# Local attention's constant buffers set once, its rotary tables and first shifted batch made by GpSimd during the feed-forward

## The chip, the cores and the metric

The kernel runs on one core of one Trainium2 chip. The metric is the device time of one execution in microseconds (us), as the median of several runs; a profiled execution gives the trace. The engines are named as in the profile: PE is TensorE (with PEld for its weight loads), DVE is VectorE, ACT is ScalarE, POOL is GpSimd and SP is SyncE, which here only issues transfers.

## What is computed

The program is a chain of four blocks, each a cross attention and a feed-forward on activations of 8 batches x 256 tokens x 128 features. The change touches the feed-forward of the third block only, which is itself a small transformer of six layers:

```python
for i in range(DEPTH):                       # DEPTH = 6
    x = attn_layer(shift_tokens(x), Wqkv[i], q_scale[i], k_scale[i], Wo[i]) + x
    x = ffn_layer(shift_tokens(x), ln_g[i], ln_b[i], W1[i], b1[i], W2[i], b2[i]) + x

def shift_tokens(t):                         # second half of the features comes from the token before
    a, s = jnp.split(t, 2, -1)
    s = jnp.pad(s, ((0, 0), (1, 0), (0, 0)))[:, :-1]
    return jnp.concatenate([a, s], -1)

def attn_layer(x, Wqkv, qs, ksc, Wo):        # 16 heads of 64
    q, k, v = split(x @ Wqkv)
    q = l2norm(q) * qs
    k = l2norm(k) * ksc
    q = q * cos * scale + rotate_half(q) * sin * scale
    k = k * cos * inv + rotate_half(k) * sin * inv
    out = local_attention(q, k, v)           # windows of 32 tokens, each sees itself and the one before
    return out @ Wo
```

## The kernel before

The activations lie in SBUF all the time, features on the partitions, as `C.XT` (128 x 2048: 8 batches of 256 tokens). `l2_ffn` first runs `first_weights`, which loads what layer 0 needs, and then per layer the stage `local_attention` and the stage `feed_forward`. Layers 0 to 4 are one loop of the program (`nc.Fori`), so the end of each of their feed-forwards is followed by a jump back to the start of the loop's code; layer 5 is a copy of the code behind the loop. There are thus six starts of the attention: layer 0 behind `first_weights`, layers 1 to 4 behind a jump back, layer 5 behind the loop's exit without a jump.

Every stage is written out by hand, one instruction stream per engine, with semaphores between them. `run_stage` ends each with POOL clearing the stage's semaphores and a barrier of all engines (L57 in the profile). No engine starts the next stage before all have come to the end of this one.

The attention works on 16 units of 128 tokens (two per batch). For each unit PE multiplies the shifted activations `xs` with `Wqkv` (L1775, six rounds of 512 columns), ACT copies each round out of PSUM and squares it (L2024, L2025), DVE sums the squares (L1897) and multiplies by the rotary table `TA` (L1900), and POOL does the other rotary half with `TB` (L1998, L2003, L2006). Scores, softmax, values and projection follow, spread over the engines.

`xs` has room for two batches. `shift(b)` on DVE (L1889, L1890) fills it for batch b: the lower 64 partitions as they are, the upper 64 one token later. PE's first round of each batch waits for `xs_ready`.

Ahead of that, DVE begins each attention with a prologue (L1873 to L1879): it zeroes the first column of `xs`, puts ones into the last column of `VV`, zeroes `VP`, fills the constant `lnb`, and makes the tables `TA` and `TB` as products of the constant `base` with the layer's `scl` and `scw`. Then come `shift(0)` and, since nothing lies between, `shift(1)`. POOL zeroes a part of `kT` (L1990) and waits for the tables; ACT loads its function table (L2010) and waits for `lnb`.

In the feed-forward POOL has one instruction: it scales `W1` (L2317). SP meanwhile loads the next layer's `Wqkv`, `Wo`, `scl` and `scw` (ten transfers, `load_attention`). DVE adds the result to `C.XT` in four pieces of 512 tokens (L2279, `residual(0)` to `residual(3)`), the first of which covers batch 0.

Of the kernel before, what the change touches and what calls it, by code (L numbers as in the profile page):

```python
# [7 lines left out]
ALU = mybir.AluOpType  # L8
# [6 lines left out]
P = 128  # L15
B, S, E = 8, 256, 128
# [1610 lines left out]
ATTENTION_LOADS = 10  # L1627
# [14 lines left out]


def first_weights(nc, C, L):

    def body(loaded, cleared, made):
# [15 lines left out]
    run_stage(nc, ["loaded", "cleared", "made"], body)  # L1662


LDEPTH, LH, LD, WIN = 6, 16, 64, 32
# [4 lines left out]
SH = 20  # L1670
# [4 lines left out]
def local_attention(nc, C, L, layer):  # L1675

    def body(ffn_loaded, tables, zeroed, xs_ready, p_full, t_full, qk_kept, v_kept0, v_kept1, qT_kept0, qT_kept1, kT_kept0, kT_kept1, t1_ready, swapped, t2_ready, n2_summed, n2_ready, root_ready, k_norm, k_scaled,
             s_ready, nm_ready, x_ready, t_ready, pt_kept, o_ready, o_kept, w_full, w_free, v_moved, own_d, own_a):
        with ExitStack() as s:
            sb = sbuf(nc, s)  # L1680
            TA = sb("TA", [P, 2, 2, LD])
            TB = sb("TB", [P, 2, 2, LD])
            lnb = sb("lnb", [P, 1])
            xs = sb("xs", [P, 2, S])
            qk = sb("qk", [P, 2, LH, LD])
# [6 lines left out]
            kT = sb("kTl", [P, 2, 8, KW])  # L1692
            VV = sb("VV", [P, 3, LH, LD + 1])
            VP = sb("VP", [P, 4, 4, LD + 1])
            nm = sb("nml", [P, 2, 4])
# [26 lines left out]
            def _(sp):  # L1722
# [7 lines left out]
                for k, name in enumerate(("b2", "ln_g", "ln_b")):  # L1730
                    sp.dma_start(L.cols[:, k:k + 1], one(name).rearrange("o p -> p o")).then_inc(ffn_loaded, 16)
                sp.wait_ge(zeroed, 1)
                for b in range(B):
# [10 lines left out]
            def _(pe):  # L1744
# [19 lines left out]
                def front(slot, n):  # L1764
# [6 lines left out]
                    if kind == "P":  # L1771
                        if r == ROUNDS[0] and u % 2 == 0:
                            pe.wait_ge(xs_ready, u // 2 + 1)
                        w = (r % 2) * INNER + (r // 2) * CH if r < 4 else 2 * INNER + (r - 4) * CH
                        nc.tensor.matmul(F[:, :], xs[:, u // 2 % 2, u % 2 * P:(u % 2 + 1) * P], Wqkv[:, w:w + CH], start=True, stop=True).then_inc(p_full, 1)  # L1775
                    else:
                        qk_kind, half = r % 2, r // 2
                        if qk_kind == 0:
                            pe.wait_ge(t2_ready, 2 * u + half + 1)
                        else:  # L1780
                            pe.wait_ge(k_scaled, 2 * u + half + 1)
                        for g in range(4):
# [89 lines left out]
            def _(dve):  # L1872
                nc.vector.memset(xs[64:P, :, 0:1], 0.0)  # L1873
                nc.vector.memset(VV[:, :, :, LD:LD + 1], 1.0)
                nc.vector.memset(VP[:, :, :, :], 0.0).then_inc(zeroed, 1)
                nc.vector.memset(lnb[:, :], 0.5 * SH * float(np.log(2.0))).then_inc(zeroed, 1)
                for p in range(2):
                    nc.vector.tensor_tensor(TA[:, p, :, :], base[:, 0, p, :, :], scl[:, :, :], ALU.mult)
                    last = nc.vector.tensor_tensor(TB[:, p, :, :], base[:, 1, p, :, :], scw[:, :, :], ALU.mult)  # L1879
                last.then_inc(tables, 1)  # L1880
                dve.wait_ge(tables, 1)
                st = Steps(dve, own_d)
# [84 lines left out]

                shift(0)
                for u in SLOTS:
# [19 lines left out]
            def _(pool):  # L1989
                nc.gpsimd.memset(kT[:, 0, :, 0:WIN], 0.0)  # L1990
                pool.wait_ge(tables, 1)
                H2 = LD // 2
# [16 lines left out]
            def _(act):  # L2009
                nc.scalar.preload_act_table_set(LN_EXP)  # L2010
                act.wait_ge(zeroed, 2)
                st = Steps(act, own_a)
# [87 lines left out]
                for u in SLOTS:  # L2100
# [19 lines left out]
                    root(u + 2, 1)  # L2120
    run_stage(nc, ["ffn_loaded", "tables", "zeroed", "xs_ready", "p_full", "t_full", "qk_kept", "v_kept0", "v_kept1", "qT_kept0", "qT_kept1", "kT_kept0", "kT_kept1", "t1_ready", "swapped", "t2_ready", "n2_summed", "n2_ready", "root_ready",
                   "k_norm", "k_scaled", "s_ready", "nm_ready", "x_ready", "t_ready", "pt_kept", "o_ready", "o_kept", "w_full", "w_free", "v_moved", "own_d", "own_a"], body)


def feed_forward(nc, C, L, layer_after):
# [241 lines left out]
    run_stage(nc, ["loaded", "xc_full", "centred", "squared", "var_ready", "offset", "logs", "y_ready", "y_squared", "v_scaled", "halved", "stepped", "root_ready", "spread_d", "spread_a", "root_spread", "scaled", "w_scaled", "b_full", "b_moved", "g_ready", "a_ready",  # L2367
                   "gelu_ready", "h_ready", "o_full", "added"], body)


def l2_ffn(nc, C):
    L = Core()
    with ExitStack() as s:
        sb = sbuf(nc, s)
        L.Wqkv, L.Wo = sb("Wqkv", [P, 3 * INNER]), sb("Wo", [P, 8, P])
        L.W1, L.W2, L.b1, L.cols = sb("W1", [P, 2 * FI]), sb("W2", [P, 3, P]), sb("b1", [P, 2, 3]), sb("cols", [P, 3])
        L.centre = sb("centre", [P, 2, P])
        L.X0 = sb("X0", [P, TOK])
        keep_input(nc, C, L.X0)
# [381 lines left out]
```

## Time and profile before

| | us |
|---|---|
| median of 3 runs (lowest, highest) | 4250.62 (4245.55, 4254.56) |
| the profiled execution's own time | 4259.72 |
| its span in the trace | 4257.9 |

| engine | busy us | share of the span | instructions |
|---|---|---|---|
| PE | 3499.6 | 82% | 23434 |
| PEld | 2217.2 | 52% | 23434 |
| DVE | 2771.7 | 65% | 8753 |
| ACT | 2172.2 | 51% | 5082 |
| POOL | 1377.1 | 32% | 1050 |

The span is the time from the first to the last instruction in the trace, and the profiled execution's own time is 1.8 us above it. Shares are means over the whole program of four blocks; the six layers of the third block take about 2420 us of it, from 1024.7 us on. The trace gives for each instruction its start, its duration and, in brackets, how long its engine had been idle and what ended that.

### The profile page before, as it was taken

How to read it: one execution, taken by the hardware profiler on the slowest of the kernel's cores; microseconds unless marked ns; L12 is line 12 of the kernel's file. 1: busy time of each engine (PE TensorE's matmuls, PEld its weight loads, DVE VectorE, ACT ScalarE, POOL GpSimd, SP SyncE). 2: the span in 40 equal slices, each digit the busy share in tenths (PEclk: the TensorE clock that was granted, in tenths of full speed). 3: DMA queues.
4: the chain of work that ended last, by engine and by line, in shares of the span. 5: the costliest groups of instructions: out<-in, count | busy, mean ns of one | idle time of the engine just before them, and what ended most of it. 6: DMA issues, size and time to landing. Idle time of an engine off the chain costs nothing. (4 is left out here: it accounts for less than half of the span.)

```text
span 4257.9 us, 70168 instructions
## 1 busy us (share of the span) xinstructions
PE 3499.6 (82%) x23434; PEld 2217.2 (52%) x23434; DVE 2771.7 (65%) x8753; ACT 2172.2 (51%) x5082; POOL 1377.1 (32%) x1050
## 2 busy tenths in 40 slices
PE   4834872486999899989998998999899967966888
PEld 3712331133776477647755774677467733433455
DVE  4675658565886688678848874887588645546533
ACT  1022321244886588668847884787488622323321
POOL 0210000002664366356616651665266400000000
PEclk6855986687999999999999999999999978986889
DMA  0004200321000000000000001000000003103100
GB/s 21 1 6 79 34 7 0 61 34 32 4 5 22 10 5 4 25 9 4 5 23 9 5 5 28 4 4 5 28 4 5 4 35 47 17 7 81 23 20 10
DMA packets 132936, 77.77 MB, mean 18 GB/s; under 512 B 56010, under 2 KB 124632, under 8 KB 132572
## 3 DMA queue, kind: packets, MB, share of 16 engines
q1 hardware_dynamic: 132572, 73.21, 8.8%
q8 instruction: 192, 3.15, 0.3%
q14 instruction: 172, 1.41, 0.1%
HBM read 52.35 MB, written 13.64 MB: 15 GB/s over the span
## 5 line engine op out<-in xcount | busy, mean ns | idle before, releaser
L1775 PE MATMUL psum<-Wqkv,xs 128*128 128x512 f32 x1152 | 626.4, 631 | 84.9 <-DVE xs L1890 53.6
L1998 POOL TENSOR_TENSOR t<-qk,TB 128x512 f32<-128x512 f32 x384 | 572.1, 1511 | 57.7 <-ACT sqk L2025 57.7
L1948 DVE CUSTOM_DVE_ANT_0 sml<-psum,win,nrq 128x160 f32<-128x160 f32 (+1 forms) x1536 | 471.7, 362 | 173.9 <-PE psum L1799 170.8
L2077 ACT ACTIVATE el<-sml,nml 128x160 f32<-128x160 f32 (+1 forms) x1536 | 510.0, 408 | 53.2 <-DVE nml L1948 51.5
L2003 POOL TENSOR_TENSOR t<-t,t 128x1024 f32<-128x1024 f32 x192 | 458.0, 2385 | 15.1
L1195 ACT ACTIVATE PT<-psum 128x1024 f32<-128x1024 f32 (+1 forms) x256 | 245.5, 969 | 404.1 <-PE psum L1038 224.4
L2006 POOL TENSOR_TENSOR t<-t,rt 128x512 f32<-128x512 f32 x192 | 202.8, 1056 | 654.4 <-DVE rt L1913 653.9
L1821 PEld LDWEIGHTS psum<-VV,pO 128*128 128x128 f32 x3072 | 379.2, 192 | 61.3 <-issue 37.3
L1821 PE MATMUL psum<-VV,pO 128*128 128x65 f32 x3072 | 389.0, 270 | 10.4 <-ACT pO L2092 6.1
L1001 PE MATMUL psum<-KS,QS 48*128 48x256 bf16 (+2 forms) x1024 | 195.6, 308 | 186.6 <-DMA KS<-qk_parts 89.9
L1799 PE MATMUL psum<-kTl,qTl 64*128 64x160 f32 (+1 forms) x3072 | 293.7, 310 | 0.0
L1799 PEld LDWEIGHTS psum<-kTl,qTl 64*128 64x128 f32 x3072 | 210.6, 186 | 135.6 <-issue 125.6
L2024 ACT ACTIVATE qk<-psum 128x512 f32<-128x512 f32 x384 | 228.9, 596 | 90.7 <-PE psum L1775 90.6
L1775 PEld LDWEIGHTS psum<-Wqkv,xs 128*128 128x128 f32 x1152 | 182.8, 198 | 154.1 <-DVE xs L1890 58.5
L2092 ACT ACTIVATE pO<-psum 128x512 f32<-128x512 f32 x384 | 229.3, 597 | 58.3 <-PE psum L1807 58.3
L1900 DVE TENSOR_TENSOR t<-qk,TA 128x1024 f32<-128x1024 f32 x192 | 256.0, 1333 | 0.0
L1807 PE MATMUL psum<-ident,el 128*128 128x128 f32 x1536 | 238.9, 278 | 19.5 <-ACT eP L2080 10.3
L1897 DVE TENSOR_REDUCE n<-sqk 128x16 f32<-128x1024 f32 x192 | 233.0, 1214 | 31.7 <-ACT sqk L2025 31.7
L1784 PE MATMUL psum<-ident,t 128*128 128x128 f32 x1536 | 250.2, 287 | 1.5 <-ACT sqk L2025 1.0
L1807 PEld LDWEIGHTS psum<-ident,el 128*128 128x128 f32 x1536 | 179.7, 141 | 132.4 <-issue 92.9
L1001 PEld LDWEIGHTS psum<-KS,QS 48*128 48x128 bf16 (+1 forms) x1024 | 54.9, 99 | 342.0 <-issue 186.5
L2025 ACT ACTIVATE sqk<-psum 128x512 f32<-128x512 f32 x384 | 229.5, 598 | 0.0
(510 smaller groups left out, 6612.7 us busy)
## 6 DMA issues: line engine op xcount, KB each, us to landing
qk_parts<-parts SPq DMA_DIRECT2D x24, 512.0 KB, 2.6
QS<-qk_parts SPq DMA_DIRECT2D x384, 32.0 KB
KS<-qk_parts SPq DMA_DIRECT2D x384, 32.0 KB
Wqkv<-in_L_ffn_Wqkv_dram SPq DMA_DIRECT2D x18, 512.0 KB, 4.6
VP<-VV SPq DMA_DIRECT2D x192, 32.5 KB, 1.9
Wo<-in_L_ffn_Wo_dram SPq DMA_DIRECT2D x6, 512.0 KB, 6.3
mi<-in_mask_Bx1xSxS_ik_dram SPq DMA_DIRECT2D x1, 2048.0 KB, 8.7
WV<-in_L_ffn_expert_wv_dram SPq DMA_DIRECT2D x4, 512.0 KB, 6.1
```

Of the source, the lines that this page charges most:

```text
L1001: mm = nc.tensor.matmul(bankA[x][:, t * S:t * S + keys], QS[r, n % NP, g, t * P:(t + 1) * P], KS[r, n % NP, g, 0:keys], start=True, stop=T ...
L1195: nc.scalar.activation(PT[:, sl % 4, :, 0:SPAN], bankB[sl % 2][:, :, 0:SPAN], ACT.Exp, scale=A.scale).then_inc(p_ready, 1)
L1775: nc.tensor.matmul(F[:, :], xs[:, u // 2 % 2, u % 2 * P:(u % 2 + 1) * P], Wqkv[:, w:w + CH], start=True, stop=True).then_inc(p_full, 1)
L1784: mm = nc.tensor.transpose(F[:, g * P:(g + 1) * P], t1[:, u % 2, qk_kind, h:h + 2, :].rearrange("p h d -> p (h d)"), C.ident[:, :])
L1799: mm = nc.tensor.matmul(SC[c % 2][:, hh, x * W:(x + 1) * W], qT[r, p, 2 * c + x, :], kT[r, p, 2 * c + x, k0:KW], start=(x == 0), stop=True ...
L1807: mm = nc.tensor.transpose(SC[c % 2][:, 0, k * P:(k + 1) * P], e[:, c % 2, k, WIN:KW], C.ident[:, :])
L1821: mm = nc.tensor.matmul(bankO[:, k * (LD + 1):(k + 1) * (LD + 1)], pO[:, c % 2, k, :], VV[:, u % 3, 4 * c + k, :], start=(k == 0), stop=(u ...
L1900: nc.vector.tensor_tensor(t1[:, u % 2, :, H, :], qk[:, :, H, :], TA[:, u % 2, :, :].unsqueeze(2).to_broadcast([P, 2, HH, LD]), ALU.mult).t ...
L1948: last = nc.vector.tensor_tensor_reduce(sm[:, c % 2, k, 0:W], SC[c % 2][:, hh, x * W:(x + 1) * W], win[:, u % 2, 0, KW - W:KW], nrq8[:, u ...
L1998: nc.gpsimd.tensor_tensor(t2[:, :, H, d * H2:(d + 1) * H2], qk[:, :, H, (1 - d) * H2:(2 - d) * H2], TB[:, u % 2, :, d * H2:(d + 1) * H2].u ...
L2003: nc.gpsimd.tensor_tensor(t, t, t2[:, :, H, :], ALU.add).then_inc(t2_ready, 1)
L2077: last = nc.scalar.activation(e[:, c % 2, k, KW - W:KW], sm[:, c % 2, k, 0:W], ACT.Exp, scale=-1.0, bias=nm[:, c % 2, k:k + 1])
```

## The change

- The buffers `xs`, `TA`, `TB`, `lnb`, `VV` and `VP` are no longer allocated in each attention but once in `l2_ffn`.
- The three constant fills (ones in `VV`, zeros in `VP`, `lnb`) go from the start of each attention to `first_weights`, where DVE does them once. The zero column of `xs` is set there by POOL, once. POOL's fill of `kT` is dropped.
- The tables and the first shifted batch are made by POOL: for layer 0 in `first_weights` (the tables after the transfers have landed), for layers 1 to 5 in the feed-forward before, the tables after the ten transfers and the shift after `residual(0)`.
- The semaphores `tables` and `zeroed` are dropped with their waits; PE no longer waits for `xs_ready` at the first batch.

```diff
+def shift_first_batch(nc, C, L, prepared, done):
+
+    nc.gpsimd.tensor_copy(L.xs[0:64, 0, :], C.XT[0:64, 0:S]).then_inc(prepared, 1)
+    nc.gpsimd.wait_ge(prepared, done + 1)
+    nc.gpsimd.tensor_copy(L.xs[64:P, 0, 1:S], C.XT[64:P, 0:S - 1]).then_inc(prepared, 1)
+
+
+def scale_tables(nc, L, prepared):
+
+    for p in range(2):
+        nc.gpsimd.tensor_tensor(L.TA[:, p, :, :], L.base[:, 0, p, :, :], L.scl[:, :, :], ALU.mult).then_inc(prepared, 1)
+        nc.gpsimd.tensor_tensor(L.TB[:, p, :, :], L.base[:, 1, p, :, :], L.scw[:, :, :], ALU.mult).then_inc(prepared, 1)
...
 def first_weights(nc, C, L):
...
+                nc.vector.memset(L.VV[:, :, :, LD:LD + 1], 1.0)
+                nc.vector.memset(L.lnb[:, :], 0.5 * SH * float(np.log(2.0)))
+                nc.vector.memset(L.VP[:, :, :, :], 0.0)
+
+            @block.gpsimd
+            def _(pool):
+                nc.gpsimd.memset(L.xs[64:P, :, 0:1], 0.0).then_inc(prepared, 1)
+                pool.wait_ge(prepared, 1)
+                shift_first_batch(nc, C, L, prepared, 1)
+                pool.wait_ge(prepared, 3)
+                pool.wait_ge(loaded, 16 * (2 + ATTENTION_LOADS))
+                scale_tables(nc, L, prepared)
...
 def local_attention(nc, C, L, layer):
...
-                        if r == ROUNDS[0] and u % 2 == 0:
-                            pe.wait_ge(xs_ready, u // 2 + 1)
+                        if r == ROUNDS[0] and u % 2 == 0 and u > 0:
+                            pe.wait_ge(xs_ready, u // 2)
...
             @block.vector
             def _(dve):
-                nc.vector.memset(xs[64:P, :, 0:1], 0.0)
-                nc.vector.memset(VV[:, :, :, LD:LD + 1], 1.0)
-                nc.vector.memset(VP[:, :, :, :], 0.0).then_inc(zeroed, 1)
-                nc.vector.memset(lnb[:, :], 0.5 * SH * float(np.log(2.0))).then_inc(zeroed, 1)
-                for p in range(2):
-                    nc.vector.tensor_tensor(TA[:, p, :, :], base[:, 0, p, :, :], scl[:, :, :], ALU.mult)
-                    last = nc.vector.tensor_tensor(TB[:, p, :, :], base[:, 1, p, :, :], scw[:, :, :], ALU.mult)
-                last.then_inc(tables, 1)
-                dve.wait_ge(tables, 1)
...
-                shift(0)
...
             @block.gpsimd
             def _(pool):
-                nc.gpsimd.memset(kT[:, 0, :, 0:WIN], 0.0)
-                pool.wait_ge(tables, 1)
...
             @block.scalar
             def _(act):
                 nc.scalar.preload_act_table_set(LN_EXP)
-                act.wait_ge(zeroed, 2)
...
 def feed_forward(nc, C, L, layer_after):
...
             @block.gpsimd
             def _(pool):
                 nc.gpsimd.tensor_scalar(W1[:, :], L.W1[:, :], L.cols[:, 1:2], None, ALU.mult).then_inc(w_scaled, 1)
+                if layer_after is not None:
+                    pool.wait_ge(loaded, 16 * ATTENTION_LOADS)
+                    scale_tables(nc, L, prepared)
+                    pool.wait_ge(added, 1)
+                    pool.wait_ge(prepared, 4)
+                    shift_first_batch(nc, C, L, prepared, 4)
```

How the instructions stand on DVE at the start of an attention (L1871 is the start of DVE's stream there), before:

```order
1203 L1871 UNCONDITIONAL_BRANCH
1204 L1873 MEMSET xs 64x2
1205 L1874 MEMSET VV 128x48
1206 L1875 MEMSET VP 128x1040
1207 L1876 MEMSET lnb 128x1
1208 L1878 TENSOR_TENSOR TA<-base,scl 128x128
1209 L1879 TENSOR_TENSOR TB<-base,scw 128x128
1210 L1878 TENSOR_TENSOR TA<-base,scl 128x128
1211 L1879 TENSOR_TENSOR TB<-base,scw 128x128
1212 L1889 COPY xs<-XT 64x256
1213 L1890 COPY xs<-XT 64x255
```

The same place in the changed kernel, where L1891 is the start of DVE's stream and L1900 and L1901 are `shift(1)`:

```order
1206 L1891 UNCONDITIONAL_BRANCH
1207 L1900 COPY xs<-XT 64x256
1208 L1901 COPY xs<-XT 64x255
1209 L1908 TENSOR_REDUCE n_9239<-sqk 128x16
1210 L1911 TENSOR_TENSOR t_9237<-qk,TA 128x2x512
```

Ten instructions ahead of `shift(1)` are gone: four fills, four tables and the two copies of `shift(0)`.

POOL's stream from the feed-forward to the next attention, before (L55 belongs to the barrier, L2388 is the loop's jump back):

```order
262 L2315 UNCONDITIONAL_BRANCH
263 L2317 TENSOR_SCALAR W1g<-W_8897,cols 128x682
264 L2132 UNCONDITIONAL_BRANCH
265 L55 ISA x2
266 L2388 REGISTER_ALU
267 L2388 COMPARE_AND_BRANCH
268 L1988 UNCONDITIONAL_BRANCH
269 L1990 MEMSET kTl 128x8x32
270 L1998 TENSOR_TENSOR t_14880<-qk,TB 128x2x8x32 x2
```

The same stretch in the changed kernel:

```order
271 L2322 UNCONDITIONAL_BRANCH
272 L2324 TENSOR_SCALAR W1g<-W_8897,cols 128x682
273 L1654 TENSOR_TENSOR TA<-base,scl 128x128
274 L1655 TENSOR_TENSOR TB<-base,scw 128x128
275 L1654 TENSOR_TENSOR TA<-base,scl 128x128
276 L1655 TENSOR_TENSOR TB<-base,scw 128x128
277 L1646 COPY xs<-XT 64x256
278 L1648 COPY xs<-XT 64x255
279 L2139 UNCONDITIONAL_BRANCH
280 L55 ISA x2
281 L2403 REGISTER_ALU
282 L2403 COMPARE_AND_BRANCH
```

Six instructions now stand between the scaling of `W1` and the barrier, and the fill of `kT` is gone behind it.

## Rows read from the trace of the kernel before

**Rows 1.** Costliest groups: PE's QKV rounds (busy, mean ns | idle before, releaser)

```profile
L1775 PE MATMUL psum<-Wqkv,xs 128*128 128x512 f32 x1152 | 626.4, 631 | 84.9 <-DVE xs L1890 53.6
```

**Rows 2.** Timeline of layer 1's start (start us, us, engine, line, instruction [idle before])

```profile
1426.92 0.75 DVE L2279 SCALAR_TENSOR_TENSOR XT<-psum,cols,XT 128x512 f32<-128x512 f32 x1 [1.76 <-PE psum L2192]
1428.81 0.31 POOL L1990 MEMSET kTl<- 128x256 f32 x1 [49.78 <-POOLq L57]
...
1431.84 1.28 ACT L2010 ACT_TABLE_LOAD   x1 [7.68 <-issue]
...
1432.29 0.06 DVE L1873 MEMSET xs<- 64x2 f32 x1 [4.62 <-issue]
...
1435.10 4.65 PE L1775 MATMUL psum<-Wqkv,xs 128*128 128x512 f32 x6 [8.22 <-DVE xs L1890]
...
1437.28 0.60 ACT L2024 ACTIVATE qk<-psum 128x512 f32<-128x512 f32 x1 [4.15 <-PE psum L1775]
...
1440.04 1.22 DVE L1897 TENSOR_REDUCE n<-sqk 128x16 f32<-128x1024 f32 x1 [4.37 <-ACT sqk L2025]
```

**Rows 3.** Timeline, PE's first multiplication of layers 2, 3 and 4

```profile
1837.72 4.72 PE L1775 MATMUL psum<-Wqkv,xs 128*128 128x512 f32 x6 [8.04 <-DVE xs L1890]
...
2239.85 9.24 PE L1775 MATMUL psum<-Wqkv,xs 128*128 128x512 f32 x14 [7.50 <-DVE xs L1890]
...
2645.89 6.08 PE L1775 MATMUL psum<-Wqkv,xs 128*128 128x512 f32 x8 [7.57 <-DVE xs L1890]
```

**Rows 4.** The page's queues: packets, MB, share of 16 engines

```profile
q8 instruction: 192, 3.15, 0.3%
```

**Rows 5.** DMA queues in 0.1 us from 1432.4, 1432.7, 1836.1, 2238.5, 2644.5 us

```profile
q14 instruction: 1, 0.01, 30.9%
...
q8 instruction: 1, 0.02, 83.1%
...
q8 instruction: 1, 0.02, 67.5%
...
q8 instruction: 1, 0.02, 59.9%
...
q8 instruction: 1, 0.02, 59.7%
```

**Rows 6.** Timeline of layer 5's start

```profile
3046.73 1.28 ACT L2010 ACT_TABLE_LOAD   x1 [4.42 <-PEq L57]
...
3049.65 4.54 PE L1775 MATMUL psum<-Wqkv,xs 128*128 128x512 f32 x6 [4.63 <-DVE xs L1890]
...
3051.65 0.60 ACT L2024 ACTIVATE qk<-psum 128x512 f32<-128x512 f32 x1 [3.64 <-PE psum L1775]
```

**Rows 7.** Stretch at layer 5's start: us, busy PE PEld DVE ACT POOL, PEclk, DMA

```profile
3046.70:3049.80 3.10, 0.15 (x1) 0.15 (x2) 2.65 (x11) 1.28 (x1) 0.31 (x1) 1.00 0.50 137
```

**Rows 8.** Timeline of layer 0's start

```profile
1024.73 0.06 DVE L1873 MEMSET xs<- 64x2 f32 x1 [12.13 <-PEq L57]
...
1027.67 6.12 PE L1775 MATMUL psum<-Wqkv,xs 128*128 128x512 f32 x8 [17.62 <-DVE xs L1890]
```

**Rows 9.** Groups of POOL, forms apart: two products of tensors

```profile
L139 POOL TENSOR_TENSOR xc<-xc,y 128x512 f32<-128x512 f32 x8 | 11.6, 1463 | 68.8 <-ACT y L153 68.8
...
L1172 POOL TENSOR_TENSOR nr<-nr,nm 128x32 f32<-128x32 f32 x32 | 7.8, 245 | 2.6
```

**Rows 10.** Timeline of layer 0's feed-forward: last load issued, first piece added

```profile
1382.58 0.38 SPq L1641 DMA_DIRECT2D scw<-in_L_ffn_k_scale_dram  x1
...
1407.16 0.75 DVE L2279 SCALAR_TENSOR_TENSOR XT<-psum,cols,XT 128x512 f32<-128x512 f32 x1 [1.76 <-PE psum L2192]
```

**Rows 11.** Waits of SP, 1376 to 1430 us (total, times, longest)

```profile
SPq L2132 <- DMA scw<-in_L_ffn_k_scale_dram: 4.7, 1, 4.7
```

**Rows 12.** Two lines of DVE (ns min/median/max, first and last start, forms)

```profile
L1902 DVE TENSOR_SCALAR n<-n x192: 160/1226/2329, 1035.0 to 3357.0; 128x16 f32<-128x16 f32 x192
...
L2274 DVE SCALAR_TENSOR_TENSOR hbg<-psum,b1s,ge x72: 743/748/752, 1397.5 to 3441.7; 128x512 f32<-128x512 f32 x48, 85x512 f32<-85x512 f32 x24
```

More of the change, by code:

```diff
@@ L1641, in load_attention, with body @@
         sp.dma_start(L.scw[:, n, H2:LD], v[:, 0:H2].to_broadcast([P, H2])).then_inc(loaded, 16)
+def shift_first_batch(nc, C, L, prepared, done):
[6 more added lines that the diff above has]
+        nc.gpsimd.tensor_tensor(L.TB[:, p, :, :], L.base[:, 1, p, :, :], L.scw[:, :, :], ALU.mult).then_inc(prepared, 1)
 def first_weights(nc, C, L):
-    def body(loaded, cleared, made):
+    def body(loaded, cleared, made, prepared):
         with nc.Block() as block:
@@ L1661, in _ @@
                     nc.vector.tensor_tensor(L.centre[rows, k, :], C.ident[rows, :], C.mean_w[rows, :], ALU.subtract).then_inc(made, 1)
-    run_stage(nc, ["loaded", "cleared", "made"], body)
+                nc.vector.memset(L.VV[:, :, :, LD:LD + 1], 1.0)
[9 more added lines that the diff above has]
+                scale_tables(nc, L, prepared)
+    run_stage(nc, ["loaded", "cleared", "made", "prepared"], body)
 LDEPTH, LH, LD, WIN = 6, 16, 64, 32
@@ L1675, in local_attention, with body @@
 def local_attention(nc, C, L, layer):
-    def body(ffn_loaded, tables, zeroed, xs_ready, p_full, t_full, qk_kept, v_kept0, v_kept1, qT_kept0, qT_kept1, kT_kept0, kT_kept1, t1_ready, swapped, t2_ready, n2_summed, n2_ready, root_ready, k_norm, k_scaled,
+    def body(ffn_loaded, xs_ready, p_full, t_full, qk_kept, v_kept0, v_kept1, qT_kept0, qT_kept1, kT_kept0, kT_kept1, t1_ready, swapped, t2_ready, n2_summed, n2_ready, root_ready, k_norm, k_scaled,
              s_ready, nm_ready, x_ready, t_ready, pt_kept, o_ready, o_kept, w_full, w_free, v_moved, own_d, own_a):
@@ L1680, in body @@
             sb = sbuf(nc, s)
[L1681 to L1684, printed above, removed]
+            TA, TB, lnb, xs, VV, VP = L.TA, L.TB, L.lnb, L.xs, L.VV, L.VP
             qk = sb("qk", [P, 2, LH, LD])
@@ L1692, in body @@
             kT = sb("kTl", [P, 2, 8, KW])
-            VV = sb("VV", [P, 3, LH, LD + 1])
-            VP = sb("VP", [P, 4, 4, LD + 1])
             nm = sb("nml", [P, 2, 4])
@@ L1731, in _ @@
                     sp.dma_start(L.cols[:, k:k + 1], one(name).rearrange("o p -> p o")).then_inc(ffn_loaded, 16)
-                sp.wait_ge(zeroed, 1)
                 for b in range(B):
@@ L2120, in _ @@
                     root(u + 2, 1)
-    run_stage(nc, ["ffn_loaded", "tables", "zeroed", "xs_ready", "p_full", "t_full", "qk_kept", "v_kept0", "v_kept1", "qT_kept0", "qT_kept1", "kT_kept0", "kT_kept1", "t1_ready", "swapped", "t2_ready", "n2_summed", "n2_ready", "root_ready",
+    run_stage(nc, ["ffn_loaded", "xs_ready", "p_full", "t_full", "qk_kept", "v_kept0", "v_kept1", "qT_kept0", "qT_kept1", "kT_kept0", "kT_kept1", "t1_ready", "swapped", "t2_ready", "n2_summed", "n2_ready", "root_ready",
                    "k_norm", "k_scaled", "s_ready", "nm_ready", "x_ready", "t_ready", "pt_kept", "o_ready", "o_kept", "w_full", "w_free", "v_moved", "own_d", "own_a"], body)
@@ L2129, in feed_forward, with body @@
     NT2 = NT // 2
-    def body(loaded, xc_full, centred, squared, var_ready, offset, logs, y_ready, y_squared, v_scaled, halved, stepped, root_ready, spread_d, spread_a, root_spread, scaled, w_scaled, b_full, b_moved, g_ready, a_ready, gelu_ready, h_ready, o_full, added):
+    def body(loaded, prepared, xc_full, centred, squared, var_ready, offset, logs, y_ready, y_squared, v_scaled, halved, stepped, root_ready, spread_d, spread_a, root_spread, scaled, w_scaled, b_full, b_moved, g_ready, a_ready, gelu_ready, h_ready, o_full, added):
         with ExitStack() as s:
@@ L2366, in _ @@
                         gelu(q, t)
-    run_stage(nc, ["loaded", "xc_full", "centred", "squared", "var_ready", "offset", "logs", "y_ready", "y_squared", "v_scaled", "halved", "stepped", "root_ready", "spread_d", "spread_a", "root_spread", "scaled", "w_scaled", "b_full", "b_moved", "g_ready", "a_ready",
+    run_stage(nc, ["loaded", "prepared", "xc_full", "centred", "squared", "var_ready", "offset", "logs", "y_ready", "y_squared", "v_scaled", "halved", "stepped", "root_ready", "spread_d", "spread_a", "root_spread", "scaled", "w_scaled", "b_full", "b_moved", "g_ready", "a_ready",
                    "gelu_ready", "h_ready", "o_full", "added"], body)
@@ L2377, in l2_ffn @@
         L.centre = sb("centre", [P, 2, P])
+        L.xs, L.TA, L.TB = sb("xs", [P, 2, S]), sb("TA", [P, 2, 2, LD]), sb("TB", [P, 2, 2, LD])
+        L.VV, L.VP, L.lnb = sb("VV", [P, 3, LH, LD + 1]), sb("VP", [P, 4, 4, LD + 1]), sb("lnb", [P, 1])
         L.X0 = sb("X0", [P, TOK])
```

## The prediction

> **What bounds the kernel now.** Read first which engine waits for what in the stage that changes. The attention's heaviest line is PE's QKV rounds, and the largest part of the idle time ahead of them, 53.6 us, ends when DVE has written `xs` [rows 1]. The page does not say whether that is one long wait per layer or many short ones, so read the timeline of a layer's start next [rows 2]. DVE's last residual starts at 1426.92 us and takes 0.75, so the feed-forward ends at 1427.67. POOL has its first instruction of the next attention at 1428.81, 1.14 us later: that is the price of the barrier and of the jump back. ACT begins only at 1431.84 and DVE at 1432.29, and the trace gives "issue" as the reason: they waited for nothing that it shows. DVE then works through its prologue, and PE's first multiplication starts at 1435.10, 8.2 us after its last, released by `xs`. ACT's first copy follows at 1437.28 and DVE's first sum at 1440.04. In this stretch nothing but the chain DVE, PE, ACT, DVE works, so what the chain's first link gives back, the whole layer gets back. The six starts have such a wait of PE each, 17.62 + 8.22 + 8.04 + 7.50 + 7.57 + 4.63 = 53.6 us [rows 2, 3, 6, 8], so this is all of it.
>
> DVE's prologue, from its first instruction to PE's first, is 1435.10 - 1432.29 = 2.81 us [rows 2], and 2.94 in layer 0 [rows 8]. That is what the change takes off the path. The question at each start is what PE waits for next.
>
> **Layers 1 to 4, behind the jump back.** PE has no wait of its own left there, so it starts as soon as its code is there. When that is the trace of before does not show directly, since the wait on `xs` hides it. It lies between two rows: POOL's 1428.81 (code at hand) and some time near DVE's 1432.29 (code late). To choose, look at the instruction queues. Queue q8 moved 192 packets, 3.15 MB [rows 4], and PE with PEld has 46,868 of the 70,168 instructions, 67 bytes for each; no other engine has enough instructions for that queue, so I take q8 as PE's. Around layer 1's start ACT and DVE fetch over q14: ACT's first instruction is at 1431.84, and at 1432.4 q14 brings a further packet, 0.6 us later [rows 2, 5]. PE's q8 has a packet at 1432.7, and in layers 2 to 4 at 1836.1, 2238.5 and 2644.5 [rows 5]. I read these as the request for the next piece of code made when the first piece begins to run, as with ACT, and so put PE's start 0.6 us before each: 1432.15, 1835.55, 2237.95 and 2643.95 (an estimate, taking the middle of each window). Against 1435.10, 1837.72, 2239.85 and 2645.89 [rows 2, 3] that gives back 2.95 + 2.17 + 1.90 + 1.94 = 9.0 us. PE would then be about as late as DVE is now.
>
> The bounds: if the packet at 1432.75 must have landed too before PE runs, it runs at 1434.1 (83.1% of 16 engines over 0.1 us is 1.33 us of transfer), and likewise at 1837.2, 2239.5 and 2645.5 with 1.08, 0.96 and 0.96 us; that leaves 1.0 + 0.5 + 0.35 + 0.4 = 2.3 us. If PE's code is at hand as POOL's is, it starts at 1428.81 and gains 6.3 us per start, 25 us in all. 9.0 is nearer to the rows of ACT and DVE, both of which had long streams of code and were late; POOL's stream per layer is short.
>
> The Trainium skill, in "Runtime: NRT & Kernel Launch", section "Instruction fetch mechanics", says that a taken branch to code outside the small window held by an engine forces a fetch of the target before it can go on. The trace agrees for ACT and DVE, whose first instructions came 3.0 and 3.5 us after POOL's. By that rule PE too is late behind a jump, which speaks against the 25 us and for the 9.0.
>
> ACT does not become the limit there: its table load ends at 1433.12 [rows 2], and the first round needs 1437.28 - 1435.10 = 2.18 us on PE, so it is full at 1434.3. DVE has only `shift(1)` ahead of its first sum, due near 1437.
>
> **Layer 5, without a jump.** ACT starts at 3046.73, right behind the barrier, and PE can start with it: 3049.65 - 3046.75 = 2.9 us earlier [rows 6]. There the clock adds something. PE's granted clock was 1.00 (2.4 GHz) over 3046.7 to 3049.8 although PE had nothing to do [rows 7]; starting inside that stretch its first round needs about half of the 2.0 us that it took before (3051.65 - 3049.65), and ACT's table load, until 3048.01, becomes what ends last. ACT's first copy moves from 3051.65 to 3048.05: 3.6 us. Were the clock to fall first, 2.9 are left; with the later rounds also quicker it could be over 4. I take 3.6.
>
> **Layer 0.** PE starts 2.94 us earlier after the barrier [rows 8], but `first_weights` now ends later: its tables wait for the same transfers that end the stage, and POOL makes them after that. A POOL product takes 245 ns at 32 columns and 1463 at 512 [rows 9]; on the line between, 128 columns take 245 + 96 x 2.54 = 489 ns, four of them 1.96 us. The net is 1.0 us (1.9 if a table costs only the 245 ns, 0 if 735).
>
> **What POOL does in the feed-forward.** Five times four tables and two copies: 4 x 0.49 for the tables, and for a copy of 256 columns at most the two-input rate, 245 + 224 x 2.54 = 0.81 us, 3.6 us together. The ten transfers are issued until 1382.96, and SP waits 4.7 us more for the last [rows 10, 11], so the tables run from about 1387.7 to 1389.7. The copies start when `residual(0)` ends at 1407.91 and are done by 1409.6, 18 us before the stage ends. POOL had nothing else there. I take the cost as nothing. The cover is lost if POOL slows DVE: beside POOL's products in the attention a DVE operation on 16 columns took between 160 and 2329 ns, while DVE's `gate` in the feed-forward, which reads PSUM, has 743 to 752 [rows 12] and has never had POOL beside it. At worst DVE is held as long as POOL works, 3.6 us in each of five feed-forwards, 18 us.
>
> The fills moved into `first_weights` run while SP waits for `Wqkv`. The dropped fill of `kT`, the dropped waits of ACT and SP, and the new places of the buffers in SBUF cost and gain nothing that a row prices.
>
> **Sum.** 9.0 + 3.6 + 1.0 = 13.6 us off the profiled execution's 4259.72: 4246.1. That execution is 9.1 us above the median of the three runs, 4250.62, and since the terms are the same in either, the median goes to 4237.0.
>
> **Rivals.** *PE's code is later still:* PE waits until the second piece has landed too. For it: the trace shows nothing of PE between barrier and `xs`. Against it: ACT and DVE did not wait for theirs. 2.3 + 3.6 + 1.0 = 6.9 us, 4243.7, which is no change within the measurement. Chance 0.14.
>
> *PE's code is at hand:* 25 + 4.6 us, 4221. For it: q8's pieces are twice as large as q14's (16 KB for 0.02 MB against 0.01). Against it: q8 was busy right at the start. Chance 0.07.
>
> *POOL holds DVE in the feed-forward:* its tables meet DVE's root chain, or its copies meet the gates. The Trainium skill, in "GPSIMD Engine Reference", section "Specifications", has POOL share its SBUF interfaces with DVE, with contention where DVE runs a two-port mode or has two SBUF inputs. The stretching of the 16-column operation [rows 12] agrees. Worked out from the rows, a full hold of 18 us makes 4237 + 18 = 4255, and slower by over 0.2% begins where each feed-forward grows by (13.6 + 8.5) / 5 = 4.4 us, more than POOL works there; it needs the copies to be slower than priced, 1.2 us each instead of 0.81, with DVE held throughout. Chance 0.13 for a hold that eats most of the gain, of which 0.05 for slower.
>
> **Numbers.** The forecast has 0.66. Runs of this kernel spread over 0.2% (4245.55 to 4254.56), and I take 0.2%, 8.5 us, as what can be told from no change. Faster: 0.66 + 0.07 = 0.73. Same: 0.14 + 0.08 = 0.22. Slower: 0.05. The forecast's own range, with 2.9 to 4.2 us in layer 5, 0 to 1.9 in layer 0, 7 to 11.3 behind the jumps (11.3 if PE is as late as DVE to the instant) and some 2 us for the median, is 4231 to 4243. The range given, 4228 to 4245, takes in the later code and leaves out the at-hand code and the hold.
>
> **What would show it.** In the trace after: PE's first QKV round has no releaser on DVE; behind a jump it starts 4 to 5 us after the last residual ends, with "issue" or nothing named, and 1.0 us after it in layer 5; ACT's first copy in layer 5 comes right behind its table load; POOL's tables end near 10 us into the feed-forward and the gates keep 0.75 us; the feed-forward keeps its length. The forecast is wrong if PE's first round still starts 7 us after the residual, if the gates stretch, or if some later wait in the attention takes back what the start gave.

## The result, and the profile after

| | before | after |
|---|---|---|
| median of 6 runs (lowest, highest), us | 4248.15 (4243.30, 4256.41) | 4226.67 (4224.88, 4235.68) |
| ratio, 95% interval | | 0.9945 [0.9936, 0.9955] |
| profiled execution, its own time, us | 4259.72 | 4227.34 |

The change took 21 to 23 us off, where 13.6 were forecast, and the median came out 1.3 us below the range. The two profiled executions are 32 us apart, but 5.7 of these lie ahead of the third block, in code that the change does not touch: the last DVE instruction before `first_weights` starts at 1010.09 us in the one and at 1004.44 in the other. So lengths are compared here, not positions.

First the rounds of QKV on PE, from the page after (busy, mean ns | idle before, releaser). L1795 answers to L1775 [rows 1]:

```profile
L1795 PE MATMUL psum<-Wqkv,xs 128*128 128x512 f32 x1152 | 619.7, 625 | 69.6 <-issue 22.3
```

DVE's `xs` is gone as a releaser, and "issue" has come in its place. The start of layer 1 shows what that is; it answers to [rows 2]:

```profile
1413.29 0.75 DVE L2286 SCALAR_TENSOR_TENSOR XT<-psum,cols,XT 128x512 f32<-128x512 f32 x1 [1.76 <-PE psum L2199]
1418.22 1.28 ACT L2018 ACT_TABLE_LOAD   x1 [7.68 <-issue]
1418.75 0.28 DVE L1900 COPY xs<-XT 64x256 f32<-64x256 f32 x1 [4.71 <-issue]
1418.85 6.69 PE L1795 MATMUL psum<-Wqkv,xs 128*128 128x512 f32 x9 [5.60 <-issue]
...
1420.97 0.60 ACT L2031 ACTIVATE qk<-psum 128x512 f32<-128x512 f32 x1 [1.47 <-PE psum L1795]
...
1423.79 1.22 DVE L1908 TENSOR_REDUCE n<-sqk 128x16 f32<-128x1024 f32 x1 [4.45 <-ACT sqk L2032]
```

The feed-forward ends at 1414.04 and PE starts 4.81 us later, waiting for nothing that the trace shows, 0.1 us after DVE. In one window of 0.1 us from 1419.5 on, q8 has a packet, about 0.7 us behind PE's start, as [rows 5] had been read:

```profile
q8 instruction: 1, 0.02, 77.6%
```

Layer 5, which answers to [rows 6]; its feed-forward ended at 3012.65:

```profile
3013.57 1.28 ACT L2018 ACT_TABLE_LOAD   x1 [4.43 <-DVEq L57]
...
3013.76 1.98 PE L1795 MATMUL psum<-Wqkv,xs 128*128 128x512 f32 x4 [1.90 <-DVEq L57]
...
3014.91 0.60 ACT L2031 ACTIVATE qk<-psum 128x512 f32<-128x512 f32 x1
```

PE starts 1.11 us after the feed-forward, and ACT copies as soon as its table is loaded, at 3014.85. What POOL does in layer 0's feed-forward, which began at 1365.23:

```profile
1376.00 0.46 POOL L1654 TENSOR_TENSOR TA<-base,scl 128x128 f32<-128x128 f32 x1 [8.74 <-DMA scw<-in_L_ffn_k_scale_dram]
...
1394.35 0.39 POOL L1646 COPY xs<-XT 64x256 f32<-64x256 f32 x1 [16.66 <-DVE XT L2286]
1394.80 0.40 POOL L1648 COPY xs<-XT 64x255 f32<-64x255 f32 x1
```

And the gates on DVE (ns min/median/max), as they were in [rows 12]:

```profile
L2281 DVE SCALAR_TENSOR_TENSOR hbg<-psum,b1s,ge x72: 745/749/752, 1383.9 to 3408.8; 128x512 f32<-128x512 f32 x48, 85x512 f32<-85x512 f32 x24
```

The gate behind the copies starts at 1395.32, when the second copy has ended (1395.20). In none of the 15 feed-forwards with copies, in the three traces of the change, does a copy run at the same time as any DVE instruction, so the gates say nothing of what POOL would do beside them.

So the starts and the feed-forward went as read. To see what else moved, cut each layer into its start (feed-forward's end to DVE's first sum), its body (DVE's first sum to the last residual of the attention) and its feed-forward. The barrier of 0.9 us between body and feed-forward is in none of them:

| us, layers 0 to 5 | before | after |
|---|---|---|
| start | - 12.38 12.18 11.64 11.72 8.60 | - 9.74 9.49 10.08 9.30 4.36 |
| body | 343.47 340.71 340.76 344.60 343.62 340.73 | 339.13 340.64 339.09 340.69 340.64 343.56 |
| feed-forward | 50.66 48.80 48.80 48.81 50.44 48.81 | 48.81 48.81 48.81 48.81 48.81 50.55 |

The starts of layers 1 to 5 give 13.5 us, and layer 0's is 1.8 us shorter, counted from the last instruction before `first_weights`. Another 11.9 us are in bodies and feed-forwards, in which the instructions are the same. The bodies take a few lengths only, and these go with PE's granted clock, as the 72 layers under "What settles it" show. Four stretches of 10 us from PE's first round on, in layer 4, of before and then of after (us, busy PE PEld DVE ACT POOL, PEclk, DMA share, GB/s):

```profile
2645.90:2655.90 10.00, 9.03 (x14) 2.98 (x14) 5.62 (x7) 5.57 (x12) 4.88 (x3) 0.77 0.05 5
2655.90:2665.90 10.00, 6.92 (x22) 3.59 (x22) 8.45 (x13) 5.41 (x13) 7.37 (x6) 0.66 0.06 13
2665.90:2675.90 10.00, 6.42 (x35) 3.92 (x34) 9.93 (x28) 6.08 (x19) 6.98 (x4) 0.92 0.01 2
2675.90:2685.90 10.00, 10.00 (x65) 6.85 (x64) 8.17 (x30) 7.64 (x18) 8.97 (x7) 0.90 0.00 0
```

```profile
2617.40:2627.40 10.00, 8.66 (x14) 2.92 (x14) 5.69 (x7) 6.52 (x13) 4.99 (x3) 0.82 0.11 16
2627.40:2637.40 10.00, 6.99 (x24) 3.46 (x24) 9.22 (x14) 6.23 (x14) 7.45 (x5) 0.83 0.07 14
2637.40:2647.40 10.00, 8.09 (x51) 5.04 (x51) 9.85 (x34) 7.60 (x22) 9.06 (x7) 1.00 0.01 2
2647.40:2657.40 10.00, 9.00 (x64) 6.41 (x62) 9.62 (x30) 7.56 (x18) 9.18 (x7) 1.00 0.00 0
```

In the second stretch PE is busy for the same 7 us in both, but the mean clock is 0.66 before and 0.83 after, and in the third stretch 35 multiplications are done before and 51 after. In both kernels PE starts at the low clock (0.50, 1.2 GHz); it comes back to 1.00 some us later and falls once more while the pipeline fills; in before that second stretch at the low clock is longer, and a third one follows.

### The profile page after: what moved, and what is told of

Read it like the earlier page. It is cut to its first block and busy times, and to the rows that moved or that the text cites. A ratio compares the mean times of both kernels' runs of the same rounds, so it can differ in the third digit from the quotient of the medians.

```text
span 4225.6 us, 70085 instructions
## 1 busy us (share of the span) xinstructions
PE 3476.3 (82%) x23384; PEld 2210.3 (52%) x23434; DVE 2756.0 (65%) x8696; ACT 2172.0 (51%) x5082; POOL 1391.5 (33%) x1081
## 5 line engine op out<-in xcount | busy, mean ns | idle before, releaser
L1795 PE MATMUL psum<-Wqkv,xs 128*128 128x512 f32 x1152 | 619.7, 625 | 69.6 <-issue 22.3
L1908 DVE TENSOR_REDUCE n<-sqk 128x16 f32<-128x1024 f32 x192 | 233.3, 1215 | 28.9 <-ACT sqk L2032 28.9
L1795 PEld LDWEIGHTS psum<-Wqkv,xs 128*128 128x128 f32 x1152 | 180.3, 195 | 137.2 <-issue 71.1
```

## The experiments

Three theories stand against each other. Theory A: shorter starts shorten a layer directly, and a layer's start also sets where in its attention the clock falls, which makes bodies of 339 to 344.6 us. Theory B: the part beyond the starts comes from the buffers' new places in SBUF. Theory C: only the starts count, in full. All ratios are to the kernel before, run beside; "starts" is the sum over layers 1 to 5 and "rest" that of the six bodies and feed-forwards, both from the one profiled execution.

| kernel | ratio [95%] | starts us | rest us |
|---|---|---|---|
| before | 1 | 56.5 | 2350.2 |
| change | 0.9945 [0.9936, 0.9955] | 43.0 | 2338.3 |
| e1 shift first | 0.9947 [0.9931, 0.9963] | 45.2 | 2336.6 |
| e2 hold of 3 fills | 0.9985 [0.9975, 0.9996] | 58.8 | 2343.2 |
| e3 places alone | 0.9987 [0.9977, 0.9998] | 55.3 | 2347.9 |
| e4 no jump | 0.9922 [0.9905, 0.9939] | 23.4 | 2353.8 |
| e5 fills once | 0.9956 [0.9943, 0.9969] | 48.8 | 2344.6 |
| e6 hold of 1 fill | 0.9982 [0.9971, 0.9992] | 51.0 | 2348.0 |
| e7 no jump, hold of 1 | 0.9930 [0.9917, 0.9942] | 28.9 | 2338.8 |
| e8 change again | 0.9947 [0.9934, 0.9959] | 42.7 | 2345.2 |
| e9 change, PE filled | 0.9939 [0.9923, 0.9955] | 43.3 | 2337.8 |
| e10 before, PE filled | 0.9988 [0.9978, 0.9998] | 56.5 | 2338.2 |
| e11 no jump, PE filled | 0.9901 [0.9883, 0.9918] | 23.3 | 2337.0 |
| e12 shift first, no jump, PE filled | 0.9906 [0.9891, 0.9921] | 30.0 | 2337.5 |
| e13 before again | 1.0010 [1.0001, 1.0020] | 55.8 | 2344.1 |
| e14 places again | 1.0008 [0.9999, 1.0017] | 55.6 | 2347.5 |
| e15 change, third trace | 0.9952 [0.9938, 0.9966] | 43.1 | 2336.4 |
| e16 shift first again | 0.9954 [0.9941, 0.9968] | 44.5 | 2340.9 |

**e1 and e16: only PE's wait, nothing on POOL.** In the kernel before:

```diff
                 nc.vector.memset(xs[64:P, :, 0:1], 0.0)
+                nc.vector.tensor_copy(xs[0:64, 0, :], C.XT[0:64, 0:S])
+                nc.vector.tensor_copy(xs[64:P, 0, 1:S], C.XT[64:P, 0:S - 1]).then_inc(xs_ready, 1)
                 nc.vector.memset(VV[:, :, :, LD:LD + 1], 1.0)
...
-                shift(0)
                 for u in SLOTS:
```

> The kernel before with one reordering on DVE: the zero column of xs and shift(0) come first at the start of each attention, the fills and the tables behind them; nothing goes to GpSimd. PE's first round then waits 0.75 us behind DVE's first instruction (0.15 for the column, 0.6 for two copies) and not 2.81, which gives 2.06 us at each of six starts, 12.4 us, and up to 1 us more in layer 5. Theory A (the starts give what they give directly, and the rest of the change's gain, about 8 us, comes from how the clock's low stretches fall in the attentions, which goes with when each starts): 0.997 of before, give or take 0.002 by the clock, and in the profile the attentions behind the start differ among themselves by the number of low stretches alone. Theory B (the rest comes from the buffers' new places in SBUF): 0.9971 and no more. Theory C (only the starts, in full): 0.9971.

> The reordered kernel (old places, nothing on GpSimd) for a second trace. Theory A: 0.9947 again, bodies and feed-forwards of 2336 to 2347 us, although its buffers lie where they lay. Theory B: it lacks the places' 5 us, so 0.9955 or more.

0.9947 and 0.9954: as much as the whole change. Layer 1's start in e1:

```profile
1417.21 0.06 DVE L1873 MEMSET xs<- 64x2 f32 x1 [4.02 <-issue]
...
1417.93 4.44 PE L1775 MATMUL psum<-Wqkv,xs 128*128 128x512 f32 x6 [5.53 <-DVE xs L1875]
...
1418.22 0.93 DVE L1877 MEMSET VP<- 128x1040 f32 x1
```

PE starts 4.74 us after the feed-forward (1413.19), as in the change, and `VP` is filled behind PE's back. What counted for PE was where `xs` stands in DVE's order; behind PE's start the rest of the prologue costs nothing that the times show. The gain of e1 is 22 us and that of e16 19 to 20, against 13 to 14 from the six starts, so theory C is too small.

**e3, e13 and e14: the buffers' places.** In the kernel before, the six buffers are allocated in `l2_ffn`, and nothing else; e13 is the kernel before itself.

```diff
+        L.xs, L.TA, L.TB = sb("xs", [P, 2, S]), sb("TA", [P, 2, 2, LD]), sb("TB", [P, 2, 2, LD])
+        L.VV, L.VP, L.lnb = sb("VV", [P, 3, LH, LD + 1]), sb("VP", [P, 4, 4, LD + 1]), sb("lnb", [P, 1])
```

> The kernel before with only the allocation changed: xs, TA, TB, lnb, VV and VP stand once for the whole block, as in the change, while all instructions stay where they were. Theory A: 1.000. Theory B: 0.998 (8 us). Theory C: 1.000.

> The kernel before once more, for a second trace and as a control. Theory A (clock): 1.000 of before, give or take 0.001; bodies and feed-forwards of the six layers together near 2350 us, as in its first trace (2053.9 + 296.3). Theory B (places): the same.

> The kernel with the new places of the buffers and nothing else, once more. It came to 0.9987, interval 0.9977 to 0.9998, so 5 us may be due to places. Theory A: 1.000 within 0.001, and no instruction shorter in the trace. Theory B: 0.9987 again, and below the control next to it by more than the intervals.

The first 0.9987 left B open. Side by side, places alone came to 1.0008 and the kernel before, against itself, to 1.0010; so B falls, and the control shows that 0.1% is within chance here. e1 has the old places and all of the gain; e16 alone would not have told, as its 0.9954 lies beside the 0.9955 that B wanted at the least, and A's 0.9947 is in its interval too.

**e2 and e6: PE's start held back in the changed kernel.** e2 has three fills, e6 the first alone:

```diff
+                for held in (t2[:, 0, :, :], t2[:, 1, :, :], ob[:, :, :])[:3]:
+                    last = nc.vector.memset(held, 0.0)
+                last.then_inc(xs_ready, 1)
...
-                        if r == ROUNDS[0] and u % 2 == 0 and u > 0:
-                            pe.wait_ge(xs_ready, u // 2)
+                        if r == ROUNDS[0] and u % 2 == 0:
+                            pe.wait_ge(xs_ready, u // 2 + 1)
```

> The changed kernel with PE's first round held back again: three fills of 1024 columns on DVE (about 2.7 us, into buffers that are written anew later) stand at the start of each attention and PE waits for the last. The starts behind a jump then come again about 7.4 us after the feed-forward's end, and layer 5's 3.8. Theory A: the gain is lost with the starts, 0.998 to 1.002 of before, and low stretches of the clock in the attentions as many as in the kernel before. Theory B: the part that is not from the starts stays, 0.998. Theory C: 0.999 to 1.000.

> The changed kernel with one fill of 1024 columns on DVE at the start of each attention, for which PE waits: starts behind a jump 0.6 to 0.9 us later than in the change, layer 5 and layer 0 about 1 us. Theory C: 5 us more than the change. Theory A: the changed kernel's starts happened to keep the clock's return at 2.8 to 4.0 us behind PE's first round in layers 0 to 4, where bodies are 339 to 340.7 us; a length of layer that is 0.7 us longer should not keep it there, so offsets between 2.8 and 6.2 occur, bodies of 341 to 344.6 and feed-forwards of 50.6 among them, and the kernel takes 10 to 20 us more than the change, although the starts cost only 5.

e2 gives back most of the gain: 0.9985, some 6 us less than before with starts a little longer, hardly more than the 0.1% of the control. e6 in layer 1:

```profile
1429.56 0.91 DVE L1894 MEMSET t<- 128x1024 f32 x1 [5.19 <-issue]
...
1430.52 6.29 PE L1795 MATMUL psum<-Wqkv,xs 128*128 128x512 f32 x8 [6.95 <-DVE t L1894]
```

It costs 0.9982 - 0.9948 (the mean of three runs of the change) = 0.0034, 14.5 us. Its starts are 51.0 - 42.9 = 8.1 us longer (more than the 5 of C, since DVE too came 0.5 us later), its rest 8.0 us longer than the change's mean. In that trace a fill of 0.9 us per layer cost as much again behind the starts, as A has it. The ratio bears out less: of its 14.5 us, 8.1 are in these starts and 1.4 in layer 0's, which leaves 5 us, about as wide as the interval.

**e5: one part of the change alone.** In the kernel before, the fills go to `first_weights`; tables and shift stay on DVE.

```diff
-                nc.vector.memset(VV[:, :, :, LD:LD + 1], 1.0)
-                nc.vector.memset(VP[:, :, :, :], 0.0).then_inc(zeroed, 1)
-                nc.vector.memset(lnb[:, :], 0.5 * SH * float(np.log(2.0))).then_inc(zeroed, 1)
```

> One part of the change alone, in the kernel before: the fills of VV, VP and lnb are done once in first_weights; the zero column, the tables and shift(0) stay on DVE at the start of each attention and PE waits for them as before. DVE's prologue is 1.2 us shorter (2.81 less the 1.24 from the first fill to the first table), so each of six starts comes 1.2 us earlier. Theory C (what a start gives comes back in full and nothing else): 7.4 us, 0.9983 of before. Theory A (a layer's length depends on where in its attention the granted clock falls, and that place moves from layer to layer with the layer's length): the 1.2 us alone say little; bodies (DVE's first sum to the last residual) of 339 to 344.6 us occur by the offset of the clock's return after PE's first round, and the ratio may come out anywhere between 0.996 and 1.002; my estimate is 1.000, no gain. In every layer a body with the same offset has the same length as in the kernels already seen, within 0.3 us.

0.9956, 19 us, which is below A's range of 0.996 to 1.002; A's estimate of no gain was wrong, as was C's 7.4. Its trace shows starts 7.7 us shorter and a rest 5.6 us shorter than in the first trace of before, and layer 0's start 1.3 us shorter; the remaining 4 us are not explained. The twelve executions ran from 4223 to 4254 us, the widest of all, and the one with the trace, at 4239.77, was 7.7 us above their median. Nor did a body with the same return of the clock have the same length within 0.3 us: in nine layers of the traces with the clock back after 6.1 to 6.2 us, the bodies are 340.7 to 343.1 us.

**e4, e7: the jump.** The loop over layers is written out in the changed kernel; e7 adds the hold of one fill.

```diff
-        with nc.Fori(0, LDEPTH - 1) as layer:
+        for layer in range(LDEPTH - 1):
             one_layer(layer, layer + 1)
```

> The changed kernel with the loop over layers 0 to 4 written out, so that no start has a jump back before it. If PE's start behind a jump waits for code, layers 1 to 4 start like layer 5 in the changed kernel: 4.4 us from the feed-forward's end to DVE's first sum and not 9.7, 21 us less than the changed kernel in all, and q8 shows no request right behind the feed-forward's end. If it is the barrier or something else, starts stay at 9.7. Theory C: 21 us less than the change, 0.9895 of before. Theory A: layer 5 of the changed kernel, whose PE started with the clock still up, had two more low stretches later (attention 343.6 us and feed-forward 50.6 in place of 340.7 and 48.8), so up to 4.6 us per layer are paid back: between 0.9895 and 0.994 of before.

> The kernel without the jump (0.9922 of before) with the same one fill at the start of each attention, so each of six starts is about 1 us later. Theory C: 6 us more, 0.9935 of before or a little more. Theory A: without the jump four of six layers had the clock fall twice early on (bodies of 343, feed-forwards of 50.6); a start 1 us later moves the clock's falls within the attention, and if bodies come back to 339 to 340.7 and feed-forwards to 48.8 in most layers, up to 4.5 us a layer are won for 1 us paid: 0.989 to 0.992 of before, faster than without the hold.

Layer 1's start in e4:

```profile
1420.44 0.75 DVE L2286 SCALAR_TENSOR_TENSOR XT<-psum,cols,XT 128x512 f32<-128x512 f32 x1 [1.76 <-PE psum L2199]
...
1422.03 1.95 PE L1795 MATMUL psum<-Wqkv,xs 128*128 128x512 f32 x4 [1.62 <-PEq L57]
...
1425.38 1.22 DVE L1908 TENSOR_REDUCE n<-sqk 128x16 f32<-128x1024 f32 x1 [2.41 <-ACT sqk L2032]
```

PE waits for the barrier alone, 0.83 us behind the feed-forward, and the DMA queues of 1420.5 to 1424 us have no line for q8 or q14. So of the changed kernel's 4.4 to 5.2 us all but about 1 us went with the jump; that PE waited there for its code is read from q8's requests behind the jump. The starts fell by 19.6 us, the ratio by 0.0023 to 0.0030, about 11 us, within A's 0.9895 to 0.994 and not at C's 0.9895: four of the six layers have bodies of 343 us, and three feed-forwards of over 50. In the trace of e7 the bodies are 339.1 or 340.7 us in five layers, and the rest is 15 us shorter for starts 5.5 us longer. But that trace is of the shortest of e7's six executions and e4's of the longest of its six; the medians are 1.6 us apart. A had e7 ahead, at 0.989 to 0.992; 0.9930 misses that and lies nearer to C's 0.9935. The ratios overlap, so the hold neither won nor cost what can be told.

**e9 to e12: PE kept busy where the pipeline fills.** Four multiplications more per attention, whose result is not used:

```diff
                     front(u, 9)
+                    if u == -2:
+                        for k in range(4):
+                            nc.tensor.matmul(bankW[:, :], xs[:, 0, 0:P], Wqkv[:, 0:CH], start=True, stop=True)
```

> The changed kernel with four multiplications added on PE in each attention, whose results nobody reads (the first round of the first batch once more, into a PSUM bank that is not in use yet), at the place where PE stands idle for 3.5 us some 9 to 13 us behind its first round. They take 4 x 0.86 us and delay nothing by more than 0.3 us. Theory A: the low stretch of the clock 11 to 19 us behind the start goes, bodies of 341 to 344 us come down to about 339 whatever the offset of the clock's return, feed-forwards keep 48.8 more often, and the kernel takes 9 to 20 us less than the change: 0.990 to 0.9925 of before. If the lengths of the bodies have another reason than the clock: 0.9945 to 0.995.

> The kernel before with the same four multiplications. Theory A: bodies of about 339 us here too, so 12 to 25 us less than before (0.994 to 0.997), and what then separates this kernel from the change with the same four is what the starts give: 15 us, 0.0036. If the gain beyond the starts has another reason than the clock, the two stay 21 to 23 us apart.

> The kernel without the jump (0.9922 of before) with the same four multiplications. Theory A: its starts are 19.5 us shorter in sum than those of the change, of which its longer bodies took back most; with bodies of about 339 us it comes to 19 us less than the change with the four, 0.985 to 0.988 of before. Theory without the clock: 0.9922 to 0.993.

> The kernel that only reorders DVE's prologue (0.9947 of before), without the jump and with the same four multiplications, nothing on GpSimd. Its starts wait 0.75 us behind DVE's first instruction, so about 0.7 us per layer more than the last kernel: 0.986 to 0.989 of before by theory A, 0.993 without the clock.

Layer 2 of e9, the second and third stretch of 10 us from PE's first round:

```profile
1832.30:1842.30 10.00, 8.95 (x32) 3.71 (x30) 9.19 (x14) 6.12 (x14) 7.44 (x5) 1.00 0.07 14
1842.30:1852.30 10.00, 8.59 (x48) 5.93 (x49) 9.76 (x32) 7.38 (x22) 9.06 (x7) 0.83 0.01 2
```

The low stretch in the second is gone, as A has it, but here the clock falls in the third instead. All four missed A's sizes: e9 came to 0.9939 (A: 0.990 to 0.9925), e10 to 0.9988 (0.994 to 0.997), e11 to 0.9901 (0.985 to 0.988) and e12 to 0.9906 (0.986 to 0.989). e9, e11 and e12 lie between A's ratios and those expected without the clock. The distance of e9 and e10, 0.0049 or 21 us, is what was expected if the gain beyond the starts has another reason than the clock. A's 15 us lie within the two intervals, so the pair does not decide between them. In the traces all four kernels have a rest of 2337 to 2338.2 us, and e9 and e10 differ by their starts alone (13.2 us, and 2.3 in layer 0). e11 is the fastest kernel of the study, 19 us ahead of the change; e12 comes close to it without any of POOL's new work.

**e8 and e15: the change again.**

> The changed kernel as it is, for a second trace and more times. Theory A: offsets of the clock's return at 2.8 to 4.1 us in layers 0 to 4 again, bodies of 339 to 340.8 there, 0.9945 of before. If it was chance in the one trace: offsets spread from 2.8 to 6.2, and the ratio nearer to 0.996.

> The changed kernel for a third trace. Its first two had bodies and feed-forwards of 2338.3 and 2345.2 us together, against 2350.2 of the kernel before. Theory A: again 2337 to 2347 and 0.9946 of before; starts 42.6 to 43.0 us in layers 1 to 5 against 56.5.

Ratios 0.9947 and 0.9952, starts 42.7 and 43.1. In e8 the clock came back after 6.2 us in layer 0 and 4.5 in layer 4, and in e15 after 6.2 in layer 0, not by 4.1 in all five layers as A had it. The rest is 2345.2 and 2336.4, 8.8 us apart in one and the same kernel, so a rest from one trace says little of a few us.

**What settles it.** For the twelve traces without the extra multiplications and with the jump, 72 layers, take for each layer body plus feed-forward and the time in it at the low clock (read by narrowing stretches until the granted clock turns). A straight line through them is 387.1 us + 0.34 us for each us at the low clock, with a correlation of 0.98: 387.9 us where the clock never fell, 394 where it was low for 20.5 us. And by the time from PE's first round until the clock is back at 1.00:

| clock back after, us | layers | body us | feed-forward over 50 us |
|---|---|---|---|
| 2.8 to 3.4 | 14 | 339.0 to 340.6, mean 339.2 | 0 |
| 3.5 to 4.2 | 17 | 340.5 to 340.9 | 0 |
| 4.3 to 4.4 | 4 | 339.1 to 342.0 | 0 |
| 4.4 to 5.2 | 15 | 342.4 to 344.6 | 13 |
| 5.2 to 6.2 | 15 | 340.7 to 343.1 | 8 |

The seven layers left are sixth layers that start with the clock up. In layers 1 to 4 of the change, 11 of 12 had the clock back by 4.2 us (three traces); with the old start (before, e13, e3, e14) it was 7 of 16, with one fill more (e6) 1 of 4. An early return is not needed for a gain, though: in e5 it was 0 of 4, and e5 came to 0.9956. The mean rest is 2340.0 us in the three traces of the change, 2338.7 in the two of the reordered kernel and 2347.4 in the four with the old start. So the change's gain is 12.9 us in the starts of layers 1 to 5 (55.8 - 42.9), 1.5 in layer 0's (the mean of three; 1.8 in the first trace) and 7.4 in the rest: 22 us, as the runs have it. Half of the 7.4 is in layer 0, whose body and feed-forward together take 394.1 to 394.2 us in all four traces with the old start and 387.9 to 391.9 in the three of the change. That a layer is longer with its time at the low clock is read from the 72 layers; that the start's length moves the clock's place rests on e6 (four layers, and a ratio that leaves 5 us), and of A's forecasts for the ratios those of e2, e4 and e6 came in, those of e5, e7 and e9 to e12 missed. Why a layer of the changed kernel's length lands on early returns so often is not shown: no run moved the place and left the length.

## Why the prediction was wrong, step by step

- *PE's start behind the jump* held: 9.0 us forecast, (7.44 + 7.25 + 6.71 + 6.78) - (4.81 + 4.71 + 5.15 + 4.43) = 9.1 measured. Layer by layer it was 2.6, 2.5, 1.6 and 2.4 us against 2.95, 2.17, 1.90 and 1.94, so part of the close sum is errors that cancel. PE is as late as DVE, and q8's second request follows its start by about 0.6 to 1.2 us. Without the jump, in e4, PE starts 0.8 to 1.5 us behind the feed-forward. That agrees with the Trainium skill ("Runtime: NRT & Kernel Launch", "Instruction fetch mechanics"), by which a taken branch to code that the engine doesn't hold waits for a fetch of it.
- *Layer 5*: ACT's first copy came 3.6 us earlier, as forecast, and DVE's first sum 4.2. But the layer as a whole gained nothing in that trace: its body and feed-forward took 343.56 + 50.55 us after and 340.73 + 48.81 before, which is 4.6 us more.
- *Layer 0*: 1.3 us for PE's start against 1.0; a table took 0.46 us on POOL, priced at 0.49.
- *POOL in the feed-forward costs nothing*: held. Tables 10.8 us into it, copies of 0.39 and 0.40 us, feed-forwards of 48.81 us as before in most layers. What the prediction feared, POOL beside the gates, did not arise: the copies ran between two DVE instructions, and what the tables met, DVE's `HT<-xc,psum`, kept its 677 to 690 ns. In the trace of before, DVE's 16-column operation [rows 12] took 160 to 173 ns without POOL beside it and 1007 to 2329 with it, while its product of `psum` and `recl` took 423 to 427 either way.
- *The step that failed* is the first part's "what the chain's first link gives back, the whole layer gets back", and with it the sum: bodies and feed-forwards were taken as fixed, and the clock was looked at in layer 5's start only. The trace of before already had bodies of 340.7 and of 344.6 us for the same instructions. That difference, up to 4 us in a body, was a term of the sum with either sign; in the change it gave 7 us in the mean of three traces, 11.9 in the first, where layer 0's body and feed-forward gave 6.2 and layer 5's took 4.6. Which part of it the starts cause stays open. The list of what could go wrong had only a wait that takes the gain back.
- The rivals did not come: PE's code was not later, not at hand, and POOL held nothing up. The range's low end was cut by a forecast that had no room for more gain than the starts hold.

## What to carry to other kernels

Before pricing a shift of the start, compare the repeats of the same stage in one trace: if their lengths differ with the same instructions, find out with what (here the granted clock) and carry that spread into the range. A prologue that stands ahead of what the bottleneck engine waits for is cheapest cured by its order: put the awaited write first. Behind this loop's jump PE, DVE and ACT started late although they waited for no semaphore, so once PE's wait was gone the jump was the next thing to take out; it was worth about 11 us where the starts alone promised 19.6.

## What the runs showed of the hardware

- In the changed kernel PE started 0.8 to 1.5 us behind the feed-forward without the jump (e4), and 4.4 to 5.2 with it.
- Over 72 layers a us at the low clock went with 0.34 us more in body and feed-forward. With starts 0.4 to 1.7 us longer in layers 1 to 4 and 2.9 in layer 5 (e6), the six bodies and feed-forwards were 8.0 us longer in the one trace.
- With PE kept busy in one gap, the clock stayed at 1.00 there, and in three of six layers it fell 21 to 23 us behind PE's first round instead (e9; 10 to 14 in the first trace of the change).
- DVE's operation of 16 columns took 160 to 173 ns without POOL beside it and 1007 to 2329 with it; one that reads PSUM took 423 to 427 either way (trace of before).
- The kernel before, measured against itself, came to 1.0010 [1.0001, 1.0020] (e13).
